# One rounded unit of four tiles in place of two of two, and another order on VectorE and ScalarE, in a compressed interaction network

## What was changed

Units Q and S become one unit T of four tiles in rounding, low part and matmuls; their products stay apart on VectorE, S now behind C. The low part of the pairs moves from GpSimd to VectorE except for the first. ScalarE rounds C ahead of the first layer's output, then T, then copies `ha`. For the last chunk T's low part is made by VectorE, and TensorE takes T ahead of R. The third layer's last matmuls and the writing of the output are split in halves.

```diff
--- before
+++ after
...
     def tiles(n):
+        if n == "T":
+            return slice(FIRST["Q"], FIRST["S"] + COUNT["S"])
         return slice(FIRST[n], FIRST[n] + COUNT[n])
...
         s_dh = sem("dp_high_ready")
-        s_hi = {n: sem(f"high_ready_{n}") for n in "PRQS"}
-        s_lo = {n: sem(f"low_ready_{n}") for n in FIRST}
+        s_hi = {n: sem(f"high_ready_{n}") for n in "PRT"}
+        s_lo = {n: sem(f"low_ready_{n}") for n in "PRTAC"}
         s_used = {n: sem(f"unit_used_{n}") for n in FIRST}
...
         s_ot = sem("out_transposed")
-        s_otc = sem("out_copied")
+        s_otc = sem("out_lower_half_copied")
+        s_otc2 = sem("out_upper_half_copied")
         s_out = sem("out_written")
...
                     sp.wait_ge(s_r16, i + 1)
+                    sp.wait_ge(s_l16, i + 1)
                     load_pairs(i + 1)
...
             sp.dma_start(z2c[0:last, :], z2rows[0:last, :]).then_inc(s_z2c, 16)
-            sp.wait_ge(s_otc, 5)
-            sp.dma_start(rows[0:last, :, :], outT[0:last, :, :]).then_inc(s_out, 16)
-            sp.dma_start(rows[last:NC, :, 0:O], outT[last:NC, :, 0:O]).then_inc(s_out, 16)
+            half = CB // 2
+            for js, done, count in ((slice(0, half), s_otc, 3), (slice(half, CB), s_otc2, 2)):
+                sp.wait_ge(done, count)
+                sp.dma_start(rows[0:last, js, :], outT[0:last, js, :]).then_inc(s_out, 16)
+                sp.dma_start(rows[last:NC, js, 0:O], outT[last:NC, js, 0:O]).then_inc(s_out, 16)
             sp.wait_ge(s_z2s, NG)
-            for s in range(0, SLABS, 2):
-                store_last(sp, s)
-            sp.wait_ge(s_out, 16 * (2 + SLABS))
+            store_last(sp, 0)
+            sp.wait_ge(s_out, 16 * (4 + SLABS))
 
...
 
-            def low16(g):
-                pool.wait_ge(s_h16, g + 1)
+            def low16_first():
+                pool.wait_ge(s_h16, 1)
                 half = slice(P // 2, P)
...
                     product16(1)
-                low("Q", c)
-                low("S", c)
-                if pairs:
-                    pool.wait_ge(s_lo["S"], c)
-                    low16(i + 1)
-                    pool.wait_ge(s_l16, i + 2)
+                if c < NC - 1:
+                    low("T", c)
 
...
             pool.wait_ge(s_p16, 1)
-            low16(0)
+            low16_first()
             pool.wait_ge(s_l16, 1)
...
                 z = z1[:, :] if c < NC - 1 else z0[:, :]
-                for t in range(FIRST[n], FIRST[n] + COUNT[n]):
+                its = range(tiles(n).start, tiles(n).stop)
+                for t in its:
                     passes = ((w1Th[:, t, :], prodh[:, t, :]), (w1Th[:, t, :], prodl[:, t, :]),
...
                     for m, (w, p) in enumerate(passes):
-                        mm = nc.tensor.matmul(z, w, p, start=first and t == FIRST[n] and m == 0,
-                                              stop=last and t == FIRST[n] + COUNT[n] - 1 and m == len(passes) - 1)
-                mm.then_inc(s_used[n], 1)
+                        mm = nc.tensor.matmul(z, w, p, start=first and t == its[0] and m == 0,
+                                              stop=last and t == its[-1] and m == len(passes) - 1)
+                mm.then_inc(s_used["S" if n == "T" else n], 1)
 
...
                 pe.wait_ge(s_h2, 8 * e + 8)
-                if e < NC // 8 - 1:
-                    pe.wait_ge(s_r0, 8 * e + 10)
-                else:
-                    pe.wait_ge(s_z1r, NC - 1)
+                pe.wait_ge(s_r0, 8 * e + 10)
                 if e % 2:
...
                 for j in range(4):
-                    for half, bank in enumerate((uz, z0 if e < NC // 8 - 1 else z1)):
+                    for half, bank in enumerate((uz, z0)):
                         rows = slice(H * half, H * half + H)
...
                                               start=True, stop=True)
+                mm.then_inc(s_u, 1)
+
+            def layer2_u_last(half):
+                pe.wait_ge(s_h2, NC - 1 + half)
+                if half == 0:
+                    pe.wait_ge(s_v, 2 * (NC // 8 - 1))
+                else:
+                    pe.wait_ge(s_z1r, NC - 1)
+                rows = slice(H * half, H * half + H)
+                for j in range(4):
+                    mm = nc.tensor.matmul((uz, z1)[half][Q * j:Q * j + Q, :], w2s[rows, :], h2[rows, j, :],
+                                          start=True, stop=True)
                 mm.then_inc(s_u, 1)
...
                 unit("C", c)
+                if c == NC - 1:
+                    layer2_u_last(0)
+                    unit("T", c)
+                    unit("R", c, last=True)
+                    return
                 unit("R", c)
...
                     layer2_sum(g - 1)
-                unit("Q", c)
-                unit("S", c, last=True)
+                unit("T", c, last=True)
                 if c + 2 < NC:
...
             chunks(step)
-            layer2_u(NC // 8 - 1)
+            layer2_u_last(1)
 
...
                 mm.then_inc(s_ot, 1)
-            layer2_sum(NG - 1)
+                if m == 1:
+                    layer2_sum(NG - 1)
 
...
                 nc.scalar.copy(prodh[:, tiles(n), :], prod1[:, tiles(n), :]).then_inc(s_hi[n], 1)
+
+            def cast_T(c):
+                act.wait_ge(s_p1["S"], c + 1)
+                act.wait_ge(s_p1["Q"], c + 1)
+                act.wait_ge(s_used["S"], c)
+                nc.scalar.copy(prodh[:, tiles("T"), :], prod1[:, tiles("T"), :]).then_inc(s_hi["T"], 1)
 
...
                 if q == 0:
-                    act.wait_ge(s_l16, g + 1)
+                    act.wait_ge(s_p16, g + 1)
                     if g >= 1:
                         act.wait_ge(s_z0, g * BUFS)
+                if q == 2:
+                    act.wait_ge(s_l16, g + 1)
                 if q < 2:
...
             def out1(c):
-                act.wait_ge(s_used["S" if c else "R"], c + 1)
+                act.wait_ge(s_used["S" if 0 < c < NC - 1 else "R"], c + 1)
                 if c >= 8:
...
                     out1(c - 1)
+                cast_dp("C", c)
                 if c + 1 < NC:
                     out0(c + 1, (k + 1) % BUFS)
-                cast_dp("C", c)
+                cast_T(c)
+                if c + 1 < NC:
+                    copy_ha(c + 1, (k + 1) % BUFS)
                 if c + 2 < NC:
...
                     second16(i + 1, k - 2)
-                cast("Q", c)
-                if c + 1 < NC:
-                    copy_ha(c + 1, (k + 1) % BUFS)
                 if k == 1 and pairs:
                     round16(i + 1)
-                cast("S", c)
                 if c + 1 < NC:
...
             act.wait_ge(s_z2s, NG)
-            for s in range(1, SLABS, 2):
+            for s in range(1, SLABS):
                 store_last(act, s)
...
                 elif c >= 2:
-                    dve.wait_ge(s_lo[n], c - 1)
+                    dve.wait_ge(s_lo[n if n in "PR" else "T"], c - 1)
                 nc.vector.tensor_tensor(prod1[:, tiles(n), :],
...
 
+            def low(n, c):
+                dve.wait_ge(s_hi[n], c)
+                nc.vector.tensor_tensor(prodl[:, tiles(n), :], prod1[:, tiles(n), :],
+                                        prodh[:, tiles(n), :].bitcast(F32), ALU.subtract).then_inc(s_lo[n], 1)
+
+            def low16(g):
+                dve.wait_ge(s_h16, g + 1)
+                half = slice(P // 2, P)
+                nc.vector.tensor_tensor(pairA[half, :], prod16[half, :], pairA[half, :].bitcast(F32),
+                                        ALU.subtract).then_inc(s_l16, 1)
+
             def layer2(e, half):
...
                 bank = uz if half == 0 else z0 if e < NC // 8 - 1 else z1
-                dve.wait_ge(s_u, e + 1)
+                dve.wait_ge(s_u, e + 1 if e < NC // 8 - 1 else e + 1 + half)
                 dve.wait_ge(s_xq, 16 * 8 * (e + 1))
...
                 mult("R", c, k)
-                mult("S", c, k)
                 if c >= 2:
...
                 mult_dp("C", c, k)
+                mult("S", c, k)
                 mult("Q", c, k)
...
                 reduce(c - 1, (k - 1) % BUFS)
+                if k == 2 and i + 1 < NS:
+                    low16(i + 1)
                 if k == 3 and s == 0 and later:
...
                 low_dp("C", c)
+                if c == NC - 1:
+                    low("T", c)
 
             chunks(step)
+            layer2(NC // 8 - 1, 0)
             reduce(NC - 1, BUFS - 1)
-            for half in range(2):
-                layer2(NC // 8 - 1, half)
+            layer2(NC // 8 - 1, 1)
             for m in range(2, 4):
...
                 nc.vector.tensor_copy(outT[:, 4 * m:4 * m + 4, 0:O],
-                                      BANKS[m].rearrange("p (j o) -> p j o", o=O)).then_inc(s_otc, 1)
+                                      BANKS[m].rearrange("p (j o) -> p j o", o=O)).then_inc(s_otc2, 1)
             reduce2(NG - 1)
```

## The computation

```python
def _cin(x, Ws, bs):
    h = x
    directs = []
    for i, (W, b) in enumerate(zip(Ws, bs)):
        z = jnp.einsum('bhd,bmd,ohm->bod', h, x, W.reshape(O, H, F))
        z = jax.nn.relu(z + b[None, :, None])
        if i < n_layers - 1:
            half = O // 2
            h, direct = (z[:, :half, :], z[:, half:, :])
        else:
            direct = z
        directs.append(direct)
    return jnp.sum(jnp.concatenate(directs, axis=1), axis=-1)
# x (2048, 32, 32), W0 (128, 1024), W1 (128, 2048), W2 (1, 2048)
```

## The kernel as it stood

| | before |
|---|---|
| time, median of 3 runs | 1956.94 us (1956.2 to 1957.0) |
| profiled execution: time / span | 1957.78 us / 1955.0 us |
| TensorE matmul busy | 1917.3 us, 98% |
| VectorE busy | 1858.5 us, 95% |
| ScalarE busy | 1622.4 us, 83% |
| GpSimd busy | 1850.0 us, 95% |
| granted TensorE clock | full speed in the profiled execution |
| chain that ended last | PE 55%, POOL 34%, DVE 4%, ACT 3% |

### Its profile

The page is one execution under the profiler, slowest core; times in us unless marked ns, Lnnn a source line. Parts: engine busy times, 40 slices in busy tenths (PEclk is TensorE's granted clock), DMA queues, the critical chain, the costliest instruction groups (busy, mean ns, idle before and its releaser), DMA issues.

```text
span 1955.0 us, 24050 instructions
## 1 busy us (share of the span) xinstructions
PE 1917.3 (98%) x7640; PEld 1372.1 (70%) x7640; DVE 1858.5 (95%) x1340; ACT 1622.4 (83%) x1815; POOL 1850.0 (95%) x583
## 2 busy tenths in 40 slices
PE   5999999999999999999999999999999999999998
PEld 2677767777777777777777777776777777677775
DVE  7999999999999999999999999999999999999996
ACT  4888888888888888888888888888888888888885
POOL 0999999999999999999999999999999999999997
PEclk9999999999999999999999999999999999999999
DMA  9898988889889888888988989898888988889872
GB/s 212 205 210 190 213 196 188 199 198 212 191 195 200 196 206 196 197 203 187 215 193 201 200 182 210 193 209 196 193 199 194 210 189 199 204 189 209 189 173 54
DMA packets 288190, 381.05 MB, mean 195 GB/s; under 512 B 109712, under 2 KB 109968, under 8 KB 287824
## 3 DMA queue, kind: packets, MB, share of 16 engines
q1 hardware_dynamic: 287016, 377.94, 85.3%
q10 hardware_dynamic: 1048, 1.59, 0.3%
HBM read 345.53 MB, written 17.84 MB: 186 GB/s over the span
## 4 chain that ended last, share of the span: by engine, by line
PE 55%; POOL 34%; DVE 4%; ACT 3%; issue 2%; DMA 1%; SPq 0%; POOLq 0%; ACTq 0%; DVEq 0%
PE z L472 37%; POOL prodl L362 32%; PE z L435 15%; DVE prod L769 2%; DVE prod L761 2%; ACT prodh L558 2%; POOL pairA L357 1%; PE z L446 1%; POOL xa L352 1%; ACT prodh L563 1%; PE uz L489 1%; DMA xlo<-x_chunks 0%; DVE prodl L791 0%; PE uz L496 0%; PE z L461 0%
## 5 line engine op out<-in xcount | busy, mean ns | idle before, releaser
L362 POOL TENSOR_TENSOR prodl<-prod,prodh 128x2048 fp32r<-128x2048 f32 x508 | 1768.8, 3521 | 69.0 <-ACT prodh L558 65.5
L558 ACT CAST prodh<-prod 128x2048 fp32r<-128x2048 f32 x508 | 754.2, 1485 | 151.7 <-DVE prod L769 147.2
L472 PE MATMUL z<-prodh,w1Th 128*128 128x512 f32 x2032 | 800.4, 394 | 10.1 <-POOL prodl L362 9.1
L472 PE MATMUL z<-prodl,w1Th 128*128 128x512 f32 x2032 | 791.8, 390 | 0.0
L472 PE MATMUL z<-prodh,w1Tl 128*128 128x512 f32 x2032 | 791.3, 389 | 0.0
L472 PEld LDWEIGHTS z<-prodh,w1Th 128*128 128x128 f32 x2032 | 381.6, 188 | 151.4 <-issue 32.7
L435 PE MATMUL z<-prod,w0T 128*128 128x512 f32 x1024 | 462.8, 595 | 7.9 <-DVE prod L740 7.0
L472 PEld LDWEIGHTS z<-prodh,w1Tl 128*128 128x128 f32 x2032 | 381.5, 188 | 81.0
L472 PEld LDWEIGHTS z<-prodl,w1Th 128*128 128x128 f32 x2032 | 381.6, 188 | 77.1
L791 DVE TENSOR_TENSOR prodl<-dp,prodh 128x1024 fp32r<-128x1024 f32 x254 | 309.9, 1220 | 58.0 <-ACT prodh L563 58.0
L435 PEld LDWEIGHTS z<-prod,w0T 128*128 128x128 f32 x1024 | 194.4, 190 | 205.2 <-issue 195.2
(11 more groups left out here) (81 smaller groups left out, 768.9 us busy)
## 6 DMA issues: line engine op xcount, KB each, us to landing
xlo<-x_chunks SPq DMA_DIRECT2D x512, 256.0 KB, 7.0
xhi<-x_chunks SPq DMA_DIRECT2D x512, 256.0 KB, 4.5
x<-x_chunks SPq DMA_DIRECT2D x512, 64.0 KB, 2.0
hbs<-direct SPq DMA_DIRECT2D x250, 64.0 KB, 2.4
hbs<-direct SPq DMA_DIRECT2D x125, 128.0 KB, 2.5
x_chunks<-in_r_x_dram SPq DMA_DIRECT2D x132, 64.0 KB, 7.7
xa<-x_chunks SPq DMA_DIRECT2D x128, 64.0 KB, 6.1
xb<-x_chunks SPq DMA_DIRECT2D x128, 64.0 KB, 5.8
```

The lines of the kernel that those rows point to most:

```text
L362: nc.gpsimd.tensor_tensor(prodl[:, tiles(n), :], prod1[:, tiles(n), :], prodh[:, tiles(n), :].bitcast(F32), ALU.subtract).then_inc(s_lo[n], 1)
L472: mm = nc.tensor.matmul(z, w, p, start=first and t == FIRST[n] and m == 0, stop=last and t == FIRST[n] + COUNT[n] - 1 and m == len(passes) ...
L558: nc.scalar.copy(prodh[:, tiles(n), :], prod1[:, tiles(n), :]).then_inc(s_hi[n], 1)
```

## Expected

The prediction took TensorE and GpSimd, running neck and neck, to bound the kernel: 1956.9 us less 18 us of TensorE's waits and 4 us at the end gives 1935 us, range 1927 to 1951.

## On the chip

Run time went up by 13.4%.

The changed kernel takes 2219.94 us, median of three runs (2219.46 to 2219.97), against 1956.94 us: a ratio of 1.134, 95% interval 1.132 to 1.137. The change costs 263 us, about 2.1 us in each of 127 chunks.

A forecast was written before the change was run, and what follows sets the result against it.

The forecast's parts named there:

- The failed step: On VectorE, 58.0 us of waits for ScalarE's rounding of dp should mostly go through the new order of products and rounding.
- VectorE stays just under TensorE: In the chunks, VectorE takes on 0.17 us per chunk for the pairs, loses most dp waits, and stays below TensorE's load.
- The price of the pairs' low part on VectorE: On VectorE, the pairs' low part was estimated at 0.68 us each, as its 128x512 reduction, or 0.17 us per chunk.
- The gain of the merged unit: On GpSimd, Q and S as one operation take 4.615 instead of 4.854 us, 0.24 us less per chunk.
- The sum: GpSimd's relief, 0.57 us per chunk with the pairs, was to remove about 18 of TensorE's 28.8 us of waits.
- The rival that I gave: TensorE and S's product wait for the whole four-tile unit: 0.15 us more per chunk, about 1972 us; slower by over 0.2%: 0.07.
- My sum of GpSimd's work: GpSimd's low parts of P, R, Q, S take 14.08 us per chunk, 14.41 us on average with the pairs, before waits.
- The end: After the last chunk, Q and S no longer queue on GpSimd (4.9 us); about 4 us gained with the earlier output.

## Review

### Why the prediction was wrong

**The main cause, which the prediction missed: ScalarE's copy of x into PSUM now comes after the 1.9 us rounding of T and the 1.2 us copy of `ha`, the first layer's output for VectorE.** VectorE needs this copy for its first product of the next chunk, and VectorE's product R in turn starts ScalarE's next round, so the delay is paid again and again: a loop of 16.55 us where a chunk took 14.9 us on average before. VectorE waited for this copy in 95 of 127 chunks; in every fourth, the pairs' operation on VectorE held the chain instead. With this copy alone put ahead again, the kernel went from 2219.9 to 2031.6 us and VectorE's wait for it from 232.1 to 0.4 us; with it alone moved late in the kernel before, that one went from 1956.8 to 2132.0 us. With the pairs' part on GpSimd, where VectorE waited for the copy in 125 chunks, putting the copy ahead was worth 215 us (2184.0 to 1968.5); 127 times the difference of 1.65 us gives an estimate of 210 us. The failed step is the one that said the new order would remove VectorE's waits, and "VectorE stays just under TensorE". It named the wait that the order removes (58.0 us for the rounding of A's and C's products, which fell to 1.3) and did not follow the other results that ScalarE hands to VectorE in the same order.

**The price of the pairs' low part on VectorE.** I took 0.68 us, from a 128x512 reduction on the same engine. It took 3.11 us. It reads both inputs from SBUF while GpSimd's subtraction reads SBUF too, and it ended 0.55 us after GpSimd's operation in flight in all 31 cases, in the changed kernel as in the kernel before with this part alone moved, although it started 1.4 to 2.1 us into that operation. The Trainium skill, "SBUF — State Buffer", section "Who interferes with whom", says that a VectorE instruction with two SBUF inputs contends with a GpSimd instruction that reads SBUF. The same page of the Trainium skill, section "Summary: rules for kernel authors", adds that the one that issues second blocks until the first has finished. The trace agrees, with these 0.55 us behind GpSimd's end. VectorE's other products and subtractions in the loop read one operand from PSUM (`ha`, `hb`, `xps`, `dp`), and kept their durations (2.28 us for the 2048-column ones). It also works the other way: in the changed kernel GpSimd's three low parts took 14.13 us in the chunk with VectorE's operation at 1026.12 and 13.75 us in the next. Moved alone in the kernel before, it cost 63 us (1956.1 to 2019.1 us). It stands ahead of C's low part there, for which TensorE's weight loads then waited 66.1 us; no run placed it elsewhere, so how much of the 63 us the place makes is not shown. In the changed kernel, putting it back gave 36 us with the copy of x late and 63 us with it early. The longer loop hides a part: with the operation on VectorE, its wait for the copy of x was 232.1 us, and 294.9 us without.

**The gain of the merged unit.** The sum counted 0.24 us per chunk off GpSimd, and 18 us of TensorE's waits. The first part is nearly right: with the copy of x and the pairs' part both put back, GpSimd's low parts took 1746.3 instead of 1775.5 us, and without the 4.9 us of the last chunk, which went to VectorE, that is 0.19 us per chunk. But TensorE waited more for GpSimd, 40.7 instead of 28.8 us, and the kernel took 1968.5 us, 0.6% more than before. The twist: one unit of four tiles is rounded, has its low part made and is multiplied in three whole steps of 1.9, 4.6 and 3.0 us. The rival that I gave, the coarse unit costing 0.15 us per chunk on such a loop, names this; it can be part of the 12 us that remain, and not the 263 us. What makes these 12 us was not isolated. VectorE waited 59.1 us for `ha` behind T's rounding, but copying `ha` ahead took 2072.3 us, as it made another loop 15.8 us long, so that run doesn't tell what the wait costs. My sum of GpSimd's work, 14.41 us per chunk, also left out its product for the pairs, 1.32 us in every fourth chunk.

**The end.** I expected 4 us from it. T's low part for the last chunk took VectorE 3.38 us: it began 1.2 us before GpSimd's last low part ended, and the same shape on SBUF inputs took 2.28 us at the start of the run with GpSimd idle. TensorE waited 1.0 us for it. With the copy of x and the pairs' part put back, the span from VectorE's last first-layer product to the end was 49.6 us, 47.7 before. So no gain shows there; the halves of this end were not tried one by one.

**What was right:** GpSimd and TensorE set the pace of the kernel before, VectorE's wait for dp's rounding would go, and GpSimd gains by the merge. None of it set the time any more once the loop over the copy of x and the pairs' operation on VectorE came in.

### What to carry to other kernels

When the order on an in-order engine changes, list every result that it hands to others, and for each one trace the loop back to itself; add the durations and compare with the chunk's period. A wait that an order removes says nothing of the waits that it makes, and a loop 2 us longer than the period costs 2 us per chunk however idle the engines are. Before work moves from GpSimd to VectorE, look at where its operands lie: with both in SBUF, and GpSimd busy, its duration includes the rest of what GpSimd is doing.

### What the runs showed of the hardware

A 64x512 subtraction on VectorE with both inputs in SBUF took 3.1 to 3.8 us beside a busy GpSimd, and a four times longer one (2048 columns) 2.28 us without. The wait isn't shown as idle time but sits in the instruction's own duration: VectorE was busy 1951.0 instead of 1858.5 us, and an estimated 79 us of the difference is waiting (31 times the 2.56 us from the operation's start to the end of GpSimd's).

In the changed kernel TensorE's granted clock fell to half for 3.4 us, 25 times, 24 of them within 1.5 us after a wait of 1.9 us. Four chunks with such a stretch took only 0.1 to 1.1 us longer than four without, as the chunk behind it was mostly shorter (14.55 instead of some 16.05 us).
